# Output projection and QKV stage of a two-layer transformer kernel: double-buffered attention outputs and gates, reordered loads and prologue

**Profiler page.** The page is one execution under the profiler, slowest core; times in us unless marked ns, Lnnn a source line. Parts: engine busy times, 40 slices in busy tenths (PEclk is TensorE's granted clock), DMA queues, the critical chain, the costliest instruction groups (busy, mean ns, idle before and its releaser), DMA issues. The chain is left out here.

```text
span 3613.1 us, 59818 instructions
## 1 busy us (share of the span) xinstructions
PE 3256.2 (90%) x17316; PEld 1907.2 (53%) x17317; DVE 2330.0 (64%) x5701; ACT 1628.0 (45%) x2465; POOL 1418.9 (39%) x1752
## 2 busy tenths in 40 slices
PE   4999999698996999998799699999999975799998
PEld 3566666575662444444566223333333254688887
DVE  2465564576885888986466488898888667222322
ACT  0323322453553666666244266666666622233332
POOL 0345445344774444443366400000000057355555
PEclk7999999899996999999899799999999988899999
DMA  2000000001447343331366654434443154444442
GB/s 91 15 22 22 15 22 3 16 12 43 153 149 146 120 119 119 119 119 52 122 213 204 152 126 109 102 98 105 108 104 95 36 204 137 164 142 143 148 141 75
DMA packets 273643, 369.21 MB, mean 102 GB/s; under 512 B 45186, under 2 KB 230642, under 8 KB 273522
## 3 DMA queue, kind: packets, MB, share of 16 engines
q1 hardware_dynamic: 253042, 314.17, 27.4%
q0 software_dynamic: 16640, 50.48, 6.4%
q10 hardware_dynamic: 3840, 3.15, 0.7%
HBM read 249.17 MB, written 128.18 MB: 104 GB/s over the span
## 5 line engine op out<-in xcount | busy, mean ns | idle before, releaser
L1301 DVE TENSOR_REDUCE full_mx<-full_psS 128x1 f32<-128x512 f32 x1024 | 660.6, 686 | 128.5 <-PE full_psS L1154 126.8
L1243 ACT ACTIVATE full_pT<-full_psT 128x1024 f32<-128x1024 f32 x512 | 497.1, 1021 | 256.9 <-PE full_psT L1175 251.7
L1243 ACT ACTIVATE causal_pT<-causal_psT 128x1024 f32<-128x1024 f32 (+3 forms) x512 | 338.7, 709 | 216.1 <-PE causal_psT L1175 215.6
L1154 PE MATMUL full_psS<-full_ks,full_qs 96*128 96x512 bf16 x1024 | 363.2, 397 | 20.8 <-DMA full_ks<-parts_dram 18.9
L1368 POOL TENSOR_SCALAR_AFFINE_SELECT causal_pT<-causal_pT 128x256 f32<-128x256 f32 x512 | 205.9, 408 | 348.6 <-ACT causal_pT L1243 343.1
L1175 PE MATMUL full_psT<-full_qs,full_ks 98*128 98x512 bf16 x1024 | 313.2, 388 | 32.8 <-DMA full_qs<-full_mrow 32.4
L1301 DVE TENSOR_REDUCE causal_mx<-causal_psS 128x1 f32<-128x384 f32 (+1 forms) x512 | 301.0, 618 | 6.4 <-PE causal_psS L1158 4.0
L1360 POOL TENSOR_TENSOR full_vp<-full_vd,full_one 128x256 f32<-128x256 f32 x64 | 37.2, 610 | 679.3 <-PE full_psO L1186 657.4
L1154 PE MATMUL causal_psS<-causal_ks,causal_qs 96*128 96x128 bf16 (+3 forms) x1024 | 274.0, 310 | 22.9 <-DMA causal_ks<-parts_dram 19.6
L1154 PEld LDWEIGHTS full_psS<-full_ks,full_qs 96*128 96x128 bf16 x1024 | 99.9, 98 | 343.9 <-DVE full_mx L1301 227.9
L1186 PE MATMUL full_psO<-full_pT,full_vp 128*32 128x512 f32 x2048 | 278.8, 617 | 0.9 <-ACT full_pT L1243 0.6
(11 more groups left out here) (269 smaller groups left out, 5915.6 us busy)
## 6 DMA issues: line engine op xcount, KB each, us to landing
exp_w<-in_moe_W SPq DMA_DIRECT2D x35, 1024.0 KB, 6.4
parts_dram<-rot_parts SPq DMA_DIRECT2D x16, 1536.0 KB, 6.0
causal_qs<-parts_dram SPq DMA_DIRECT2D x384, 64.0 KB, 2.2
parts_dram<-mid_parts SPq DMA_DIRECT2D x16, 1536.0 KB, 6.0
full_qs<-parts_dram SPq DMA_DIRECT2D x384, 64.0 KB, 2.2
causal_ks<-parts_dram SPq DMA_DIRECT2D x360, 64.0 KB, 2.2
full_ks<-parts_dram SPq DMA_DIRECT2D x360, 64.0 KB, 2.2
exp_rt<-rows_dram SPq DMA_DIRECT2D x35, 260.0 KB, 3.0
```

What stands on the lines that cost most here:

```text
L1154: last = nc.tensor.matmul(psS[:, m, 0:seen(qt)], qs[p1][0:KS, h, qt * P:(qt + 1) * P], ks[p1][0:KS, h, 0:seen(qt)], start=True, stop=not b ...
L1243: nc.scalar.activation(pT[:, u % 2, 2 * pr:2 * pr + 2, first_q(u):T], psT[:, pr, :, first_q(u):T], ACT.Exp, scale=HD ** -0.5).then_inc(exp ...
L1301: nc.vector.reduce_max(out, scores, axis=AX.X).then_inc(max_done, 1)
```

**Old kernel.**

- median of 3 runs: 3626.11 us (3614.43 to 3626.88)
- the profiled execution, its own time: 3614.91 us
- its span: 3613.1 us
- PE busy in the span: 3256.2 us (90%)
- DVE busy: 2330.0 us (64%)
- ACT busy: 1628.0 us (45%)
- POOL busy: 1418.9 us (39%)
- first and last start of a transpose into mid_psA: 1723.5 and 2003.9 us

**Computes.**

```python
# layer 1, first half: causal rotary attention, then its output projection, gated, added to x
out = jnp.einsum('bhqk,bkhd->bqhd', attn, v).reshape(b, t, c)
x = x + ga * jnp.einsum('btc,cd->btd', out, w_out)
# layer 1, second half: norm and modulation, then q, k, v of a full attention with 16 heads
h = _layernorm(x, axis=-1) * (1 + cb) + sb
q = (h @ Wq + bq)
k = (h @ Wk + bk)
v = (h @ Wv + bv)
...
x = x + gb * _L1_ffn_ref(h, ...)
```

**Patch.** The attention output and the gate get two buffers each, with a semaphore for each buffer; the load of batch b waits for the gate product of batch b - 2 in place of b - 1. SyncE issues the attention output of batch 0 first, then its gate, w_out, batch 1, the modulation rows, and only then Wv, Wq, Wk and bv. TensorE waits for w_out ahead of the first projection and for the other three ahead of the first round. In the prologue, the transposes of attention output 2 stand ahead of those of normed batch 0, on TensorE and in ScalarE's copies.

```diff
-        gate = sb("gate", [P, C])
-        att = sb("att", [P, J, C])
+        gate = [sb(f"gate{i}", [P, C]) for i in range(2)]
+        att = [sb(f"att{i}", [P, J, C]) for i in range(2)]
...
@@ block.sync
-            for ap, name in ((wo, "w_out"), (wq, "Wq"), (wk, "Wk"), (wv, "Wv")):
-                sp.dma_start(ap[:], d[name].rearrange("(k p) n -> p k n", p=P)).then_inc(weights, 16)
-            sp.dma_start(bv[:], d["rows"][ROWS.index("bv")].partition_broadcast(P)).then_inc(weights, 16)
-
-            def load(b):
-                if not (isinstance(b, int) and b == 0):
-                    sp.wait_ge(yg_done, b)
-                sp.dma_start(gate[:], k.mrows_dram[2, b].partition_broadcast(P)).then_inc(gate_loaded, 16)
-                sp.dma_start(att[:], k.att_dram[b]).then_inc(att_loaded, 16)
+            def load(b, p):
+                if not (isinstance(b, int) and b < 2):
+                    sp.wait_ge(yg_done, b - 1)
+                sp.dma_start(att[p][:], k.att_dram[b]).then_inc(att_loaded[p], 16)
+                sp.dma_start(gate[p][:], k.mrows_dram[2, b].partition_broadcast(P)).then_inc(gate_loaded[p], 16)
...
-            load(0)
+            load(0, 0)
+            load_weights(wo, "w_out").then_inc(w_out_loaded, 16)
+            load(1, 1)
             load_modulation(0, 0)
+            for ap, name in ((wv, "Wv"), (wq, "Wq"), (wk, "Wk")):
+                load_weights(ap, name).then_inc(weights, 16)
+            sp.dma_start(bv[:], d["rows"][ROWS.index("bv")].partition_broadcast(P)).then_inc(bv_loaded, 16)
+            load(2, 0)
             load_modulation(1, 1)
-            load(1)
-            load(2)
+            load(3, 1)
             load_modulation(2, 0)
             store_source(0, 0)
-            load(3)
             with sp.Fori(0, rounds - 2) as i:
                 for p in range(2):
                     store_source(2 * i + p + 1, 1 - p)
-                    load(2 * i + p + 4)
+                    load(2 * i + p + 4, p)
...
@@ block.tensor
-            pe.wait_ge(weights, 80)
-            transpose_attention(0)
+            transpose_attention(0, 0, 0)
+            pe.wait_ge(w_out_loaded, 16)
             project_out(0)
-            transpose_attention(1)
+            transpose_attention(1, 0, 1)
             project_out(1)
-            transpose_h(0)
-            transpose_attention(2)
+            transpose_attention(2, 1, 0)
+            transpose_h(0, 3)
             project_out(2)
+            pe.wait_ge(weights, 48)
             round_(0)
...
@@ block.scalar
             copy_attention(0)
             copy_attention(1)
+            copy_attention(2)
             modulate(0, 0)
-            copy_attention(2)
             round_(0)
```

More of the change, by code:

```diff
@@ L1422, in output_and_qkv_phase @@
         psQ = ps("psQ", [P, 2, T])
-        weights, gate_loaded, att_loaded = sem("weights"), sem("gate_loaded"), sem("att_loaded")
+        w_out_loaded, weights, bv_loaded = sem("w_out_loaded"), sem("weights"), sem("bv_loaded")
+        gate_loaded = [sem(f"gate_loaded{i}") for i in range(2)]
+        att_loaded = [sem(f"att_loaded{i}") for i in range(2)]
         aT_ps, aT_done, y_done, yg_done, x_done = sem("aT_ps"), sem("aT_done"), sem("y_done"), sem("yg_done"), sem("x_done")
@@ L1438, in _, with load_weights @@
         def _(sp):
-            for ap, name in ((wo, "w_out"), (wq, "Wq"), (wk, "Wk"), (wv, "Wv")):
-                sp.dma_start(ap[:], d[name].rearrange("(k p) n -> p k n", p=P)).then_inc(weights, 16)
-            sp.dma_start(bv[:], d["rows"][ROWS.index("bv")].partition_broadcast(P)).then_inc(weights, 16)
-            def load(b):
-                if not (isinstance(b, int) and b == 0):
-                    sp.wait_ge(yg_done, b)
-                sp.dma_start(gate[:], k.mrows_dram[2, b].partition_broadcast(P)).then_inc(gate_loaded, 16)
-                sp.dma_start(att[:], k.att_dram[b]).then_inc(att_loaded, 16)
+            def load(b, p):
[3 more added lines that the diff above has]
+                sp.dma_start(gate[p][:], k.mrows_dram[2, b].partition_broadcast(P)).then_inc(gate_loaded[p], 16)
+            def load_weights(ap, name):
+                return sp.dma_start(ap[:], d[name].rearrange("(k p) n -> p k n", p=P))
             def load_modulation(b, p):
@@ L1495, in _, with transpose_attention @@
         def _(pe):
-            def transpose_attention(b):
-                pe.wait_ge(att_loaded, 16 * b + 16)
+            def transpose_attention(b, i, p):
+                pe.wait_ge(att_loaded[p], 16 * i + 16)
                 if not (isinstance(b, int) and b == 0):
                     pe.wait_ge(aT_done, b)
-                if not (isinstance(b, int) and b < 2):
+                if not (isinstance(b, int) and b < 3):
                     pe.wait_ge(hT_done, b - 1)
-                to_channels(nc, k, psA, att).then_inc(aT_ps, 1)
+                to_channels(nc, k, psA, att[p]).then_inc(aT_ps, 1)
             def project_out(b):
@@ L1512, in project_out, with transpose_h @@
                 last.then_inc(y_done, 1)
-            def transpose_h(b):
+            def transpose_h(b, copied=None):
                 pe.wait_ge(z_done, b + 1)
-                pe.wait_ge(aT_done, max(min(b + 2, B), 2) if isinstance(b, int) else b + 2)
+                pe.wait_ge(aT_done, copied or (min(b + 2, B) if isinstance(b, int) else b + 2))
                 to_channels(nc, k, psA, z).then_inc(zT_done, 1)
@@ L1546, in round_ @@
                     if left > 3:
-                        transpose_attention(b + 3)
+                        transpose_attention(b + 3, i + 1 + p, 1 - p)
                     project_qk(b, p, [1])
@@ L1618, in _, with residual @@
         def _(dve):
-            def residual(b):
+            def residual(b, i, p):
                 dve.wait_ge(y_done, b + 1)
-                dve.wait_ge(gate_loaded, 16 * b + 16)
+                dve.wait_ge(gate_loaded[p], 16 * i + 16)
                 if not (isinstance(b, int) and b == 0):
                     dve.wait_ge(x_done, b)
-                nc.vector.tensor_tensor(y[:], psY[:], over_tiles(gate[:]), ALU.mult).then_inc(yg_done, 1)
+                nc.vector.tensor_tensor(y[:], psY[:], over_tiles(gate[p][:]), ALU.mult).then_inc(yg_done, 1)
                 dve.wait_ge(yg_done, b + 1)
@@ L1660, in round_ @@
                     if left > 3:
-                        residual(b + 3)
+                        residual(b + 3, i + 1 + p, 1 - p)
                     split(b, p, [2, 3])
-            dve.wait_ge(weights, 80)
-            residual(0)
+            residual(0, 0, 0)
             normalize(0)
-            residual(1)
+            residual(1, 0, 1)
             normalize(1)
-            residual(2)
+            residual(2, 1, 0)
+            dve.wait_ge(bv_loaded, 16)
             round_(0)
```

**After the run.** New time over old: 0.9939, so faster.

The changed kernel took 3595.35 us (median of 8 runs, 3586.93 to 3612.40) against 3616.69 us for the kernel before on the same chips (8 runs, 3613.30 to 3627.14): a ratio of 0.9939, 95% interval 0.9916 to 0.9962, so about 22 us faster (14 to 30).

A forecast was written before the change was run, and what follows sets the result against it. It took the middle stage's steady rounds as bound by TensorE (142.1 of 151 us), with the gain in the prologue: v 19.7 us earlier, less 0.7 for VectorE's queue, 19.0 us less, 3607 us, 8 in 10 between 3594 and 3617.

The forecast's parts named there:

- The steady rounds gain nothing: Middle stage's steady rounds: TensorE busy 142.1 of 151 us; second buffers win at most the remaining 6%, counted as nothing.
- The first transposes start 3.0 us earlier: Prologue: first attention load moves from 1717.9 to 1714.9 us, so the transposes start about 3.0 us earlier, near 1720.6.
- Projection 0 ends 9.4 us behind the first transposes: Prologue: first projection ends at 1730.0 us, as far behind the first transposes as before, 9.4 us.
- Batches 1 and 2 are there when TensorE comes to them: Prologue: batch 1 has landed when projection 0 ends at 1730.0 us; load 2 is there near 1736.4.
- The first v projection comes 19.7 us earlier: End of prologue: v starts near 1743.7 us instead of 1763.4, 19.7 us earlier.
- Two steps of the forecast's sum: Prologue: from projection 0's end at 1730.0 us to projection 1's near 1736.8, and from there to v near 1743.7.
- VectorE's queue takes back 0.7 us in the first round: First round: VectorE gets the same work in less time, so 0.7 us is taken off the gain.
- Loads issued a batch earlier might collide with the stores: Strongest way to slower: each of 16 batches stretched by 1.6 us, eating the 19 us, 3633 us; slower given 0.03.
- a forecast of 19.0: Whole gain: the rounds behind the prologue shift as a block, 19.0 us less, giving 3607 us.
- the gain is above 0.5%: Whole kernel: faster by more than 0.5% given 0.50, within 0.5% 0.47, slower 0.03.

**Why the prediction held, and which of its terms were off.**

**The main cause.** With one buffer, TensorE stood idle in the stage's prologue waiting for the attention outputs of batches 1 and 2 (6.37 and 5.68 us), and ran the transposes and projections behind each wait mostly at half clock (granted 0.62 and 0.55; they took 1.97 and 5.26, 1.97 and 6.33 us, against 1.04 and 3.72, 1.09 and 3.62 after). The second buffer takes away both waits: with the two buffers alone the stage, counted from the issue of the causal stage's last store to the first score matmul of full attention, fell from 338.1 to 325.0 us. The load order takes a further 4.6 us (320.4 us with both), and the order of the transposes the last 2.7 us (317.7). These shares come from one trace each; the output projection of batch 0 (projection 0), the same work in all of them, took 6.36, 5.08 and 6.61 us in the three, so up to 1.5 us of the 4.6 may belong to the order of the transposes. The load order alone is worth 9.7 us, for part of its gain is a shorter wait that the second buffer removes anyway.

What TensorE's start consists of, from the last store of the stage ahead, by the timelines:

| stretch | before | after | gained |
|---|---|---|---|
| store issued to first transposes | 12.27 | 7.67 | 4.6 |
| to the end of projection 0 | 9.36 | 9.78 | -0.4 |
| to the transposes of batch 1 | 6.36 | -0.16 | 6.5 |
| to the end of projection 1 | 8.34 | 5.87 | 2.5 |
| to the first v projection | 15.81 | 6.56 | 9.2 |
| first round of the steady loop (round 0), to the second v projection | 16.79 | 19.20 | -2.4 |

**Point by point.**

- *The steady rounds gain nothing, because TensorE is busy there and waits for no load.* Right: ten batches take 172.31 us before and 172.29 after.
- *The first transposes start 3.0 us earlier, by the place of their load in the queue.* Mis-sized: 4.6 us. The load was issued 3.1 us earlier (1717.88 to 1714.79), and it also came into use sooner, 4.05 us after its issue in place of 5.68, with neither the weights nor its gate in front of it. By the later batches, which have no weights in front, the gate is the larger part, an estimated 1.2 us: they were in use 4.6 and 4.9 us after their issue behind the gate, and 3.6 and 3.5 us ahead of it (the kernel before with the load order alone).
- *Projection 0 ends 9.4 us behind the first transposes.* 9.8 us; it still runs mostly at half clock (granted 0.52 up to 1728.4 us).
- *Batches 1 and 2 are there when TensorE comes to them, and the work behind them runs at or near full clock.* Right, both: no matmul waits for them, and the granted clock is 1.00 from 1728.4 to 1740.8. Batch 2 is there only just in time: the weight loads of its transposes wait 0.31 us for it.
- *The first v projection comes 19.7 us earlier.* 22.4 us, by the two sizes above and because projection 1, left between 3.6 and 6.3 us, took 3.72. Two steps of the forecast's sum do not follow from its terms alone: from the end of projection 0 to that of projection 1 they give 5.7 to 9.4 us, of which it took 6.8 without a reason (5.7 measured), and from there to v 6.7 us, where it took 6.9 (6.6 measured).
- *VectorE's queue takes back 0.7 us in the first round.* This size, set without a row, was the most wrong: 2.4 us. VectorE works through a fixed chain in the prologue (residual, normalize, residual, normalize, residual); it waited 1.76 us for GpSimd's reciprocal root of batch 1 and normalized that batch first, so the residual of batch 2 started 3.2 us behind its projection's end, and TensorE then idled 3.22 us ahead of projection 3. The kernel before had no gap there; its wait in this round was one of 1.04 us for the load of batch 3, a fourth one, which the forecast did not count and which is gone. The addition into x also took 2.35 us in place of 1.22, next to a GpSimd operation that ran from 1744.40 to 1746.76: it ended 1.08 us behind that, about the time that it takes alone. The Trainium skill's page "SBUF — State Buffer", section "SBUF: two separate sides", says that a VectorE instruction with two SBUF inputs and a GpSimd instruction that reads SBUF exclude one another on a shared port; the trace agrees with 1.22 us alone and 2.35 us beside one.
- *Loads issued a batch earlier might collide with the stores and make the rounds 1.6 us longer.* It did not happen; over 151 us of steady rounds the DMA share is 0.63 against 0.59, and the rounds are equal.

The misses of +2.7 us at the first v projection and of -1.7 us in round 0 partly cancel, which is luck, and 0.4 us more are won behind round 0; so the stage's 20.4 us stand against a forecast of 19.0, and the measured 22 us against the same. Most of the distance between 3607 and 3595.35 us is the base: the prediction subtracted from a median of 3 runs, 3626.11, where 8 runs gave 3616.69. Whether the gain is above 0.5%, to which it gave 0.50, is not settled: 0.6%, with an interval of 0.4 to 0.8.

On the clock, two runs with the gaps filled are the evidence that it is idle time and not the loads beside them. With 12 matmuls on constants in each gap of the kernel before, and every load as before, projection 2 took 3.72 us in place of 6.33 and the stage 333.2 us in place of 338.1; with 22 both projections took 3.72 us, but the fillers outlasted the gaps and the stage stayed at 337.5 us. The Trainium skill's page "TensorE: Matmul & The Clock Gate", section "What's actually happening", puts it so: "the default state is throttled, and activity releases the throttle." The trace after the change agrees: 0.52 of full clock up to 1728.4 us, 1.00 behind it.

Left open: why the kernel with the two buffers alone gained 14 to 25 us by time where its traced stage gained 13.1; the traced execution was the slowest of its eight. What also was not tried is a round 0 whose VectorE work is spread out, so the 2.4 us given back are read from the trace and not from a run of their own.

**What to carry to other kernels.**

A stage whose steady rounds are bound by TensorE can still lose some 20 us in its prologue, as here, where one buffer chains each load behind the consumer of the last; look at the first rounds on their own, since averages over the stage hide them. Price a TensorE wait there as the idle time plus what the work behind it loses at the lower clock (here 6.4 and 2.5 us, 5.7 and 3.5 us), and order the work in the prologue so that no run of short operations with gaps stands ahead of a long one. Then look one engine further: when the waits go, the next chain (here VectorE's, beside GpSimd) sets the first round and takes some of it back (2.4 us here).

**What the runs showed of the hardware.**

- The clock fell in gaps much shorter than the 5 to 6 us waits. In the changed kernel with the old order of transposes, behind gaps of 1.54, 1.63 and 1.11 us around transposes of 1.1 us, the next projection ran at a granted 0.53; in the kernel before with 12 filler matmuls in each gap it fell behind two gaps of 1.1 us (projection 1 took 5.31 us). After the change it held through gaps of 1.11 and 1.21 us, and through the single one of 3.22 us ahead of projection 3 (which took 3.72 us), so the length of one gap does not decide it.
- When the clock rises is not fixed either: projection 0, the output projection of the first batch and the same work in every run, took 5.08 to 6.61 us in the seven profiles.
- VectorE's addition of two SBUF operands (128x1024 f32) took 1.22 us alone and 2.35 us beside a GpSimd operation that reads SBUF; its product with one input in PSUM took 1.21 us beside one.
- Of two loads issued together, the order matters: the 512 KB attention output was in use 3.5 to 3.6 us after the first issue when it went first, and 5.0 to 5.3 us after it when the 128 KB gate went first.
